# Mean and deviation of each row tile taken in the stage that finishes the residual

## The edit

A helper, `RowNorm`, takes statistics and mean of one row tile right after that tile's residual add, on VectorE; ScalarE takes the tile's square root and VectorE its reciprocal one tile later. It is called in the input load (which now loads `x` in four pieces) and in the five stages that finish a residual before another norm. Mean and reciprocal deviation are kept in two tiles that outlive the stages, and the norm stage begins with the normalizing instruction.

```diff
@@ -72,38 +72,76 @@
     pass
 
 
+class RowNorm:
+
+
+    def __init__(self, nc, g, st):
+        self.g = g
+        self.stats = st.sbuf("stats", [P, NT, 6])
+        self.std = st.sbuf("std", [P, NT])
+        self.stats_done, self.mean_done = st.sem("stats_done"), st.sem("mean_done")
+        self.std_done, self.rstd_done = st.sem("std_done"), st.sem("rstd_done")
+
+    def mean(self, nc, dve, t):
+        nc.vector.bn_stats(self.stats[:, t, :], self.g.x[:, t, :]).then_inc(self.stats_done, 1)
+        dve.wait_ge(self.stats_done, t + 1)
+        nc.vector.bn_aggr(self.g.mv[:, t, :], self.stats[:, t, :]).then_inc(self.mean_done, 1)
+
+    def root(self, nc, act, t):
+        act.wait_ge(self.mean_done, t + 1)
+        nc.scalar.activation(self.std[:, t:t + 1], self.g.mv[:, t, 1:2], ACT.Sqrt,
+                             bias=self.g.ln_eps[:, 0:1]).then_inc(self.std_done, 1)
+
+    def invert(self, nc, dve, t):
+        dve.wait_ge(self.std_done, t + 1)
+        nc.vector.reciprocal(self.g.rstd[:, t:t + 1], self.std[:, t:t + 1]).then_inc(self.rstd_done, 1)
+
+
 def load_constants(nc, g, x, ident, ones):
 
     with Stage(nc, "init") as st:
+        rn = RowNorm(nc, g, st)
+        x_loaded = [st.sem(f"x_loaded{n}") for n in range(NT // 2)]
         loaded = st.sem("loaded")
-        cast = st.sem("cast")
+        cast, eps_put = st.sem("cast"), st.sem("eps_put")
         with nc.Block() as block:
             @block.sync
             def _(sp):
-                sp.dma_start(g.x[:, :, :], x.rearrange("(t p) d -> p t d", p=P)).then_inc(loaded, 16)
+                for n in range(NT // 2):
+                    sp.dma_start(g.x[:, 2 * n:2 * n + 2, :], x[2 * n * P:(2 * n + 2) * P, :].rearrange(
+                        "(t p) d -> p t d", p=P)).then_inc(x_loaded[n], 16)
                 sp.dma_start(g.ident[:, :], ident).then_inc(loaded, 16)
                 sp.dma_start(g.ones[:, :], ones).then_inc(loaded, 16)
 
             @block.vector
             def _(dve):
-                dve.wait_ge(loaded, 48)
+                nc.vector.memset(g.ln_eps[:, :], LN_EPS).then_inc(eps_put, 1)
+                nc.vector.memset(g.rms_eps[:, :], RMS_EPS).then_inc(cast, 1)
+                for t in range(NT):
+                    if t % 2 == 0:
+                        dve.wait_ge(x_loaded[t // 2], 16)
+                    rn.mean(nc, dve, t)
+                    if t >= 1:
+                        rn.invert(nc, dve, t - 1)
+                dve.wait_ge(loaded, 32)
                 nc.vector.tensor_copy(g.ident16[:, :], g.ident[:, :]).then_inc(cast, 1)
-                nc.vector.memset(g.ln_eps[:, :], LN_EPS).then_inc(cast, 1)
-                nc.vector.memset(g.rms_eps[:, :], RMS_EPS).then_inc(cast, 1)
-                dve.wait_ge(cast, 3)
+                rn.invert(nc, dve, NT - 1)
+                dve.wait_ge(rn.rstd_done, NT)
+                dve.wait_ge(cast, 2)
+
+            @block.scalar
+            def _(act):
+                act.wait_ge(eps_put, 1)
+                for t in range(NT):
+                    rn.root(nc, act, t)
 
 
 def layer_norm(nc, g, name, turn=True, rows_dram=None, prefetch=None):
 
 
     with Stage(nc, name) as st:
-        stats = st.sbuf("stats", [P, NT, 6])
-        mv = st.sbuf("mv", [P, NT, 2])
-        std = st.sbuf("std", [P, NT])
-        rstd = st.sbuf("rstd", [P, NT])
         xn = st.sbuf("xn", [P, NT, D]) if turn else g.xt[:, :, :].rearrange("p k (a d) -> p (k a) d", d=D)
-        stats_done, mean_done, std_done = st.sem("stats_done"), st.sem("mean_done"), st.sem("std_done")
-        rstd_done, normed, turned, copied = st.sem("rstd_done"), st.sem("normed"), st.sem("turned"), st.sem("copied")
+        normed, turned, copied = st.sem("normed"), st.sem("turned"), st.sem("copied")
         rows_stored = st.sem("rows_stored")
         with nc.Block() as block:
             if prefetch is not None and rows_dram is None:
@@ -125,21 +163,11 @@
             @block.vector
             def _(dve):
                 for t in range(NT):
-                    nc.vector.bn_stats(stats[:, t, :], g.x[:, t, :]).then_inc(stats_done, 1)
-                for t in range(NT):
-                    dve.wait_ge(stats_done, t + 1)
-                    nc.vector.bn_aggr(mv[:, t, :], stats[:, t, :]).then_inc(mean_done, 1)
-                dve.wait_ge(std_done, 1)
-                nc.vector.reciprocal(rstd[:, :], std[:, :]).then_inc(rstd_done, 1)
-                dve.wait_ge(rstd_done, 1)
-                for t in range(NT):
-                    nc.vector.tensor_scalar(xn[:, t, :], g.x[:, t, :], mv[:, t, 0:1], rstd[:, t:t + 1],
+                    nc.vector.tensor_scalar(xn[:, t, :], g.x[:, t, :], g.mv[:, t, 0:1], g.rstd[:, t:t + 1],
                                             ALU.subtract, ALU.mult).then_inc(normed, 1)
 
             @block.scalar
             def _(act):
-                act.wait_ge(mean_done, NT)
-                nc.scalar.activation(std[:, :], mv[:, :, 1], ACT.Sqrt, bias=g.ln_eps[:, 0:1]).then_inc(std_done, 1)
                 for t in range(NT if turn else 0):
                     act.wait_ge(turned, t + 1)
                     nc.scalar.activation(g.xt[:, :, t * P:(t + 1) * P],
@@ -204,6 +233,16 @@
                         dve.wait_ge(made, t + 1)
                         nc.vector.tensor_tensor(g.x[:, t, :], g.x[:, t, :], g.ps[:, t % 4, :],
                                                 ALU.add).then_inc(added, 1)
+                        dve.wait_ge(added, t + 1)
+                        rn.mean(nc, dve, t)
+                        if t >= 1:
+                            rn.invert(nc, dve, t - 1)
+                    rn.invert(nc, dve, NT - 1)
+
+                @block.scalar
+                def _(act):
+                    for t in range(NT):
+                        rn.root(nc, act, t)
 
 
 class HeadPacks:
...
@@ -1192,7 +1237,11 @@
                 nc.scalar.activation(o_int[:, t, :], rounded[:, t, :], ACT.Copy, bias=-ROUND).then_inc(ints, 1)
                 if t >= 1:
                     put(act, t - 1)
+                if t >= 4:
+                    rn.root(nc, act, t - 4)
             put(act, NT - 1)
+            for t in range(NT - 4, NT):
+                rn.root(nc, act, t)
 
 
 
@@ -1811,15 +1860,26 @@
         last(gather, add_picks)
         return
     added = st.sem("added")
+    rn = RowNorm(nc, g, st)
     with nc.Block() as block:
         @block.gpsimd
         def _(pool):
             gather(pool, added)
 
+        @block.scalar
+        def _(act):
+            for t in range(NT):
+                rn.root(nc, act, t)
+
         @block.vector
         def _(dve):
             for t in range(NT):
                 add_picks(dve, t, added)
+                dve.wait_ge(added, top_k * (t + 1))
+                rn.mean(nc, dve, t)
+                if t >= 1:
+                    rn.invert(nc, dve, t - 1)
+            rn.invert(nc, dve, NT - 1)
 
 
 def moe(nc, g, name, a, experts, top_k, wr, br, w1, w2, b1_cols, b2_rows, gated, shared=False, out=None):
```

More of the change, by code:

```diff
@@ L187, in self_attention @@
             made, added = ou.sem("made"), ou.sem("added")
+            rn = RowNorm(nc, g, ou)
             with nc.Block() as block:
@@ L2557, in decoder_kernel @@
         g.ln_eps, g.rms_eps = sb("ln_eps", [P, 1]), sb("rms_eps", [P, 1])
+        g.mv, g.rstd = sb("row_mv", [P, NT, 2]), sb("row_rstd", [P, NT])
         g.ps = stack.enter_context(nc.psum_tensor("ps", [P, 8, 512], F32))
```

## The computation

```python
def _layernorm(x, axis=-1, eps=1e-05):
    m = jnp.mean(x, axis=axis, keepdims=True)
    v = jnp.var(x, axis=axis, keepdims=True)
    return (x - m) / jnp.sqrt(v + eps)
...
    x = x + _L0_attn_ref(_layernorm(x, axis=-1), ...)
    x = x + _L0_xattn_ref(_layernorm(x, axis=-1), ctx_2048, ...)
    x = x + _L0_ffn_ref(_layernorm(x, axis=-1), ...)
    x = x + _L1_attn_ref(_layernorm(x, axis=-1), ...)
    x = x + _L1_xattn_ref(_layernorm(x, axis=-1), ctx_2048, ...)
    x = x + _L1_ffn_ref(_layernorm(x, axis=-1), ...)
    return x
```

## Baseline

| What | us |
|---|---|
| median of three runs | 3226.52 |
| profiled execution, its own time | 3217.41 |
| span of the profiled execution | 3215.6 |
| TensorE busy in the span | 2853.8 (89%) |
| VectorE busy | 1326.0 (41%) |
| ScalarE busy | 1031.2 (32%) |
| eight statistics (L128) in one norm stage | 4.84 |
| one aggregation (L131), median | 0.148 |
| one square root of eight columns (L142) | 0.30 |
| one reciprocal of eight columns (L133) | 0.203 |
| VectorE idle before a gathered add of the first expert sum (L1807), after the first two | 0.42 to 0.78 |
| VectorE idle before an add of a self-attention output (L205) | 2.75 |

### Profiler output for the unedited kernel

One profiled execution on the slowest core, in us unless ns is written; L12 is line 12 of the kernel. 1 busy time (PEld: TensorE's weight loads), 2 busy tenths in 40 slices (PEclk: granted clock), 3 DMA queues, 4 the chain that ended last, 5 costly groups with the idle time before them and its releaser, 6 DMA issues. The chain is left out here.

```text
span 3215.6 us, 42764 instructions
## 1 busy us (share of the span) xinstructions
PE 2853.8 (89%) x14366; PEld 1838.8 (57%) x14366; DVE 1326.0 (41%) x2132; ACT 1031.2 (32%) x2385; POOL 1066.5 (33%) x994
## 2 busy tenths in 40 slices
PE   7987989994897788799959989999998898999997
PEld 3453444434785355588848845555555756777762
DVE  3475346756112157543442255555554450111115
ACT  1462425552110156333310034444443202222220
POOL 2362225661111036144411045555543002212216
PEclk9899989996898889899989999999999989999998
DMA  2332532400896243244334332122120109999986
GB/s 88 73 86 104 161 89 60 89 1 32 306 323 212 70 90 69 97 140 144 134 108 151 88 135 82 65 68 79 65 78 10 40 9 299 348 338 347 340 284 204
DMA packets 307133, 442.61 MB, mean 138 GB/s; under 512 B 34658, under 2 KB 168162, under 8 KB 307012
## 3 DMA queue, kind: packets, MB, share of 16 engines
q1 hardware_dynamic: 278596, 369.72, 37.1%
q0 software_dynamic: 13440, 44.05, 4.3%
q10 hardware_dynamic: 14976, 27.27, 2.4%
HBM read 327.58 MB, written 88.08 MB: 129 GB/s over the span
## 5 line engine op out<-in xcount | busy, mean ns | idle before, releaser
L1692 PE MATMUL ps<-moe_blocks_xgt,moe_blocks_w 128*128 128x128 f32 (+1 forms) x3072 | 362.6, 276 | 7.2 <-DMA moe_blocks_b1s<-rb_cols 5.2
L2522 POOL TENSOR_TENSOR normed<-normed,xa_core_rinv 128x257 f32<-128x257 f32 (+1 forms) x256 | 266.2, 1062 | 273.1 <-DVE xa_core_rinv L2453 273.1
L1692 PEld LDWEIGHTS ps<-moe_blocks_xgt,moe_blocks_w 128*128 128x128 f32 (+1 forms) x3072 | 349.3, 184 | 12.1 <-issue 9.5
L1674 PE MATMUL ps<-moe_blocks_w,moe_blocks_ht 128*128 128x512 f32 (+1 forms) x624 | 284.9, 593 | 0.0
L2489 ACT ACTIVATE normed<-ps,xa_core_nmax 128x257 f32<-128x257 f32 (+1 forms) x256 | 173.8, 685 | 322.8 <-DVE xa_core_nmax L2448 322.3
L2448 DVE TENSOR_REDUCE xa_core_nmax<-ps 128x1 f32<-128x257 f32 (+1 forms) x256 | 164.6, 684 | 250.5 <-PE ps L2399 250.5
L1763 DVE COPY moe_blocks_y<-ps 128x512 f32<-128x512 f32 x104 | 71.9, 692 | 455.6 <-PE ps L1674 455.6
L2399 PE MATMUL ps<-xa_core_k,xa_core_q 128*128 128x512 f32 x512 | 243.7, 599 | 13.3 <-DVE xa_core_k L2438 11.8
L511 POOL TENSOR_TENSOR sa_w<-sa_w,sa_core_rinv 128x256 f32<-128x256 f32 (+3 forms) x128 | 159.4, 1255 | 240.4 <-DVE sa_core_rinv L458 240.4
L2425 PE MATMUL ps<-xa_core_pt,xa_core_v 128*128 128x512 f32 x512 | 225.2, 592 | 0.7 <-DVE xa_core_pt L2461 0.7
L1640 POOL COPY moe_blocks_idx<-moe_index 128x1 uint32 (+1 forms) x104 | 19.2, 184 | 560.5 <-PE ps L1665 437.3
(11 more groups left out here) (311 smaller groups left out, 5443.6 us busy)
## 6 DMA issues: line engine op xcount, KB each, us to landing
moe_blocks_w<-L_ffn_rw SPq DMA_DIRECT2D x80, 704.0 KB
moe_blocks_w<-L_ffn_rw SPq DMA_DIRECT2D x80, 512.0 KB
moe_blocks_w<-L_ffn_w SPq DMA_DIRECT2D x24, 1408.0 KB
moe_y<-moe_blocks_y ACTq DMA_DIRECT2D x104, 256.0 KB
sa_packed<-sa_parts SPq DMA_DIRECT2D x192, 128.0 KB
k_raw<-xa_kq_raw SPq DMA_DIRECT2D x64, 256.0 KB, 2.0
v_rows<-normed SPq DMA_DIRECT2D x64, 256.0 KB
xa_core_k<-k_raw SPq DMA_DIRECT2D x32, 512.0 KB
```

The costliest lines, as they stand in the source:

```text
L1674: mm = nc.tensor.matmul(g.ps[:, 6 + s % 2, :], ht[0:fn, s % 2, f, :], w2s[s][0:fn, f, :], start=(f == 0), stop=(f == NF - 1))
L1692: mm = nc.tensor.matmul(g.ps[0:fn, 2 + s % 2 + 2 * half, f * P:(f + 1) * P], w1s[s][:, k, half * F + f0:half * F + f0 + fn], xgt[:, s % 2, ...
L2522: ins = nc.gpsimd.tensor_tensor(prob[:, n % PR, lo:hi], prob[:, n % PR, lo:hi], rinv[:, n % PR, m:m + 1].to_broadcast([P, hi - lo]), ALU.mult)
```

## Measured

About level: a run takes 0.25% less time than it did.

| | median of 20 runs, us | range, us |
|---|---|---|
| before | 3226.07 | 3219.67 to 3235.05 |
| changed | 3217.94 | 3210.23 to 3225.17 |

The ratio is 0.9975, with a 95% interval of 0.9966 to 0.9984: 8.1 us faster, between 5.2 and 11.0.

The account below looks back on a forecast made before the run. Each norm opens with VectorE alone; gains depend on whether the stage before hides that work and the next starts sooner. -4.5 - 4.65 - 4.65 + 1.35 + 2.4 + 1.8 = -8.25 us, giving 3218 us, range 3210 to 3227.

Parts of the forecast that it names:

- Six microseconds of opening work leave every norm stage: At all six norms: 6.0 us of VectorE work, done while TensorE idles, moves into the stage before.
- Where TensorE or the gather sets the pace, seven tiles' statistics cost nothing: Self-attention outputs and first expert sum: seven tiles' statistics hidden, 1.35 us tail; two norms gain about 4.65 us each.
- The first norm gains 4.5 us: Norm after the input load: the same tail, with two tiles at its end, leaves a gain of about 4.5 us.
- Two cross outputs have no idle time, and lose 2.4 and 1.8 us: Both cross outputs: about 1.05 us more per tile, 8.4 and 7.8 us longer against 6.0 saved.
- The first cross attention's norm gains nothing: Behind this norm TensorE waits for a weight load, which begins 1.35 us later behind the longer tail.
- The sum of -8.25 us: Whole kernel: the gains and losses of the terms for the norms add up to -8.25 us.

## Looking back

### Why the prediction was right in its time and partly wrong in its terms

The main cause of the measured gain: the norms' statistics moved into stages where VectorE was waiting anyway. With the change made only at the three norms that follow the input load, the first expert sum and the second self-attention output, the kernel took 3210.72 us against 3225.78 (ratio 0.9951, 0.9935 to 0.9968: 15.8 us less by the ratio). With the change made only at the other three, it took 3228.02 us (ratio 1.0002, 0.9992 to 1.0012). The whole change had 3217.94 against 3226.07 us, and 3220.18 against 3222.72 in a second timing. The forecast was 3218.

*Six microseconds of opening work leave every norm stage.* Right. In the second cross attention's norm the time from last residual add to first normalizing instruction went from 8.12 to 3.33 us, the 4.8 that 6.0 less a tail of 1.2 gives.

*Where TensorE or the gather sets the pace, seven tiles' statistics cost nothing.* Right at the mechanism; the size was too large. VectorE's idle time before a self-attention output's add shrank from 2.75 to 1.76 us and did not vanish. Forecast were 4.65 us for each of two norms; up to the first normalizing instruction they gained 4.2 and 4.8 us, up to the next stage's first matrix instruction 3.9 and 3.9 over all traces. The part given back lies in the transposes behind the norm. In one trace of the changed kernel, TensorE's timeline and clock behind the second self-attention output read (timeline, then busy time in stretches, whose third figure from the end is the granted clock):

```profile
1321.17 6.60 PE L184 MATMUL ps<-identity,xa_kq_ln_xn 128*128 128x128 f32 x32 [3.98 <-DVE xa_kq_ln_xn L166]
```

```profile
1320.00:1321.00 1.00, 0.00 (x0) 0.00 (x0) 0.43 (x1) 0.00 (x0) 0.00 (x0) 0.65 0.00 0
1321.00:1322.00 1.00, 0.83 (x4) 0.83 (x5) 1.00 (x4) 0.00 (x0) 0.00 (x0) 0.50 0.20 57
...
1326.00:1327.00 1.00, 1.00 (x7) 1.00 (x6) 0.00 (x0) 0.74 (x2) 0.00 (x0) 0.50 1.00 356
1327.00:1328.00 1.00, 0.77 (x6) 0.53 (x5) 0.00 (x0) 0.82 (x3) 0.00 (x0) 0.94 1.06 385
```

TensorE had been idle for 3.98 us instead of 8.75, but the clock had already fallen to its lower level, 1.2 GHz, and came back only near the transposes' end; they took 6.60 us, and the next stage's first matrix instruction came 14.33 us after the first normalizing one instead of 13.05. In the kernel before, the clock was back 3 us after they began and they took 5.13:

```profile
1328.25 5.13 PE L156 MATMUL ps<-identity,xa_kq_ln_xn 128*128 128x128 f32 x32 [8.75 <-DVE xa_kq_ln_xn L136]
```

```profile
1330.00:1331.00 1.00, 1.00 (x7) 1.00 (x6) 1.00 (x4) 0.60 (x1) 0.00 (x0) 0.50 0.95 350
1331.00:1332.00 1.00, 1.00 (x10) 1.00 (x9) 0.38 (x1) 0.89 (x2) 0.00 (x0) 0.90 0.12 45
```

Five of the six traces with this norm's statistics taken early have transposes of 6.6 us. In the sixth the clock was still at its upper level when they began and fell a microsecond later; they took 5.42 us.

*The first norm gains 4.5 us.* Mis-sized: 2.7. The input load ends at 12.88 us with the new work in it, not at the 11.3 that 4.5 of the 6.0 us would leave (9.79 plus 1.5). In the order of the program VectorE's first reciprocal stands ahead of the third tile's statistics, and it waited 0.91 us for a square root whose table load of 1.28 us had only begun at 5.50 us, with the first mean. From there a tile took 0.85 us, and VectorE did not wait for rows again. Up to the first normalizing instruction the norm gained 3.1 us; the transposes behind it gave 0.5 back (6.3 us against 5.8 in the means). The Trainium skill (ScalarE: Activation LUTs, section What ACT_TABLE_LOAD costs) gives a load about 1283 ns; the trace agrees, 1.28 us.

*Two cross outputs have no idle time, and lose 2.4 and 1.8 us.* The rate was right: a tile went from 1.39 to 2.36 us in the first, and up to the first normalizing instruction the two lost 2.3 and 1.7 us in every trace. Behind that instruction the last expert norm lost 2.1 us more, a term that the forecast lacked: 23.05 us for the whole stretch became 26.91. The first expert norm, with the same instructions, lost 0.1 there (10.8 and 10.9 us in the means).

Both expert norms also store their rows and issue loads at their start; before, the loads had six microseconds in which nothing else moved. Now they stand right ahead of the store: in the last norm the DMA engines were up to 96% busy while 18 to 107 GB/s moved, and the store began 4.9 us after the first normalizing instruction. With the store issued ahead of the loads it began after 2.7 us, so it is shown that the loads hold it up. That was no remedy as such, since the norms stayed at 11.2 and 11.3 us: in the first one the routing then waited for its own weights, and in the last one a packet of 16 KB from the instruction queue ran during the store and the store ended late.

Such a packet seems to hold a part of the 2.1 us as well. It ran during the last norm's store in two of three traces of the changed kernel, which took 12.74 and 12.53 us from the first normalizing to the first routing instruction, and not in the third, which took 11.25. Three traces with this norm as before, without such a packet, took 9.86 to 9.92 us, so the loads ahead of the store are worth about 1.3 us here, an estimate from one trace against three. The line is that of the changed kernel's first trace (DMA packets by queue, 2558.5 to 2567.5 us: packets, MB, share of 16 engines).

```profile
q8 instruction: 1, 0.02, 0.6%
```

Why the loads kept the engines busy for so long is open. The Trainium skill (DMA: Bandwidth & Descriptors, section Specifications) names 512 bytes as the least transfer for full rate, and the same trace does not bear out smaller packets as the reason: packets below 512 bytes took 9.4 of the 48.7 us of engine time between 2557 and 2561 us, and 200 packets of 512 bytes took 37.7, which is 188 ns each, where the same loads had 29 ns a packet in the kernel before.

*The first cross attention's norm gains nothing.* Right: TensorE waited 15.39 us for the same weight load instead of 13.88, and the stretch became 1.5 us longer; 1.35 had been forecast.

*The sum of -8.25 us.* Here the forecast step failed although the time agrees. Measured between fixed instructions around each norm, from the last stage's first add to the next stage's first matrix instruction, the terms add up to -2.7 us, not -8.25: three gains were 1.8, 0.75 and 0.75 us too large and one loss 2.1 us too small. The first timing gave -8.1 us; the second one (ratio 0.9992, 0.9981 to 1.0004) gave -2.6, which is what these terms say. Without the last expert layer the two kernels took 2563.04 and 2553.59 us, 9.5 us apart where the means at the five norms give 6.5. The three losing norms alone cost no time that could be measured, where their terms add 7.8 us and the forecast had 5.55; the three gaining ones alone gave 15.8 us, where theirs give 10.5. The whole change with the store put ahead of the loads gave 9.4 us (ratio 0.9971, 0.9959 to 0.9983), where its trace gives 3.0. So five of these six timings show 3 to 7 us more than the norms account for, though the interval of the gaining three (10.3 to 21.0) reaches down to their terms. Moving all tiles by the 96 bytes that the change takes gave 0.9994 (0.9983 to 1.0005), and the unchanged kernel against itself 0.9999 (0.9988 to 1.0010), so neither is likely to account for all of it. Where the rest comes from is open: the traces show no gain between the norms, twenty executions of one kernel spread over 15 us, and the experts of the last layer, untouched by the change, alone ranged from 471 to 480 us. That the forecast hit 3218 within 0.1 us is then partly luck: errors of its terms and this open part cancelled.

### What to carry to other kernels

Moving small work out of a stage that begins with it pays where the stage ahead leaves that engine idle between tiles; where the same engine sets the pace there, about one microsecond per tile comes back and eats the gain, so choose stage by stage (the three paying places alone were 15.8 us faster, the whole change 8.1 and 2.6 in its two timings). A shorter stage also takes away the head start of what was issued at its beginning: ask which load, and which store behind it, used the time that is removed. And where executions spread over 15 us, compare stretches between fixed instructions over several traces before believing a sum that fits.

### What was not expected of the hardware

The transposes behind the second self-attention output took longer when they came sooner: 5.13 to 5.94 us after 8.75 us of idle TensorE in five traces, 5.42 us in one and 6.6 us in five after 3.98 us. The clock was at its lower level for the first 3 us of them in the kernel before, and for 3.4 and nearly 6 us in two traces of the changed one.

The routing's first matrix instruction started either 9.9 or 11.4 us after the first normalizing one in the first expert layer, in equal kernels (9.92 and 11.41 us in two traces of the kernel before). The traces show what goes with it: in the later one a single packet of 16 KB from the instruction queue, of 0.97 us, ran during the store of the rows, and the store ended at 10.1 us instead of 8.5. With this norm as before, the two traces without such a packet have 9.90 and 9.92 us, the three with one 11.30 to 11.46. That the packet delays the store was not tested by a run of its own.
